# One core, cross-interaction tower: the bias as a row of the other-field products, and late matmul banks moved one group on

## Chip, cores, metric

One core of one Trainium2 chip. The metric is device time in microseconds of one launch. Before the change: median 154.79 us of three runs (154.69 to 155.46).

## What is computed

For each of 512 samples, 26 table rows of 32 numbers are gathered (`e[b, field, k]`). A two-layer cross-interaction network follows, summed over k, then a small multilayer perceptron:

```python
def _cin_layer(x_prev, x0, W, b):
    return jnp.einsum('bik,bjk,hij->bhk', x_prev, x0, W) + b[None, :, None]
x1 = _cin_layer(inputs, inputs, W1, b1)
x2 = _cin_layer(x1, inputs, W2, b2)
z = jnp.sum(jnp.concatenate([x1, x2], axis=1), axis=-1)
h = relu(concat([z, dense_ctx]) @ W_top1 + b_top1)
h = relu(h @ W_top2 + b_top2)
y = h @ W_top3
```

## The kernel before, in words

**Moments instead of layers.** Since only the sum over k is wanted, the kernel never forms x1 for each k. The 26 fields are split into two halves c = 0, 1 of C = 13. For each sample VectorE writes into `feat` the 91 products of two fields of one half (PAIRS), zeros up to row 96 (LIN), and the 13 fields themselves (rows 96 to 108, so ROWS = 109). `diag` holds the 26 fields and a column of ones. TensorE multiplies the two (L961) and gets all products of three fields, all products of two and all sums of one, summed over k: the moments. ScalarE copies them out of PSUM (L420, L421) into `mom_x` (a half's rows against the other half's fields and the ones), `mom_s` (against the half's own fields) and, with L428 and L437, `mom_l` (cross terms of two fields and sums of single fields, packed in four groups of 32 rows, XG = 4).

**Coefficients, once, at the start.** W1 and W2 are turned into coefficient tables: `own` matmuls (L882) into `coef`, whose last column of CW = 183 is the bias term; `other` matmuls (L895), ten banks through three PSUM banks, which VectorE adds into `coef` with `add_other` (L809); TensorE transposes from `turn` (L937), which ScalarE copies into `coef_x`, `coef_s`, `w1T`, `crossT` and `bsumT` (L452). `bsum` holds the bias column of `coef` (L837).

**Tiles.** The batch is four tiles of 128 samples. `moments(t)` runs eight groups of eight samples, n = 0 to 3 for half 0 and n = 4 to 7 for half 1, through two PSUM slots. `contract(t)` (L991) then sums coefficients times moments into `z_ps`: 26 `x_terms`, the z1 terms (2 with `w1T`, 4 with `crossT`), 13 `s_terms` and one with `bsumT`. The perceptron of tile t-1 (L1046, L1060, L1069) is threaded between the groups of tile t.

**The order.** Each engine runs a fixed order written out by hand. In tile 0, TensorE still has start-up work between its groups: the last two `other` banks stand behind groups 0 and 1, twelve transposes (banks 2, 3, 4 of `turn`) behind group 3, one more behind group 5, and the rest ahead of and inside `contract(0)`. A group of half c needs `s_pairs[c]`, which VectorE raises from `products_of` (L737), in half 1 once after the first eight samples and once after the rest. The transposes of bank 2 need all ten `add_other`. On VectorE, tile 0 runs: transpose the rows of half 0, store, products, `add_other` 0 to 4, half 1's fields and diagonals, `add_other` 5 to 9, half 1's products, `bsum`, `fold`. The banks from 6 on reuse PSUM that groups wrote, so L935 waits for ScalarE's copies of group 6.

**The gather.** GpSimd issues 88 indirect DMAs (L399), 22 for a tile, 13 of them for half 0. Four small tables come another way, with one-hot matmuls: VectorE's `match`, `split`, `place` and `choose` for j = 0 to 3 (L597 to L623).

The lines that say most of the order around the change:

```python
if t == 0 and n < 2:
    other(2 * OTHER_HALF - 2 + n)
if t == 0 and n == CHUNKS - 1:
    turn(FIRST, EARLY - 1)
if t == 0 and n == CHUNKS + 1:
    turn(EARLY - 1, EARLY)
```

Of the kernel before, what the change touches and what calls it, by code (L numbers as in the profile page):

```python
# [14 lines left out]
def dlrm_cin_tower(nc, dense_ctx, ids, tables, w_top1, b_top1, w_top2, b_top2, w_top3, w1, b1, w2, b2, out):  # L15
    P = 128
# [27 lines left out]
    EXT = 2 * C - 1  # L44
    CW = 2 * PAIRS + 1
    XG = -(-C // QUADS)
    CROSS = C * C
# [27 lines left out]
    with ExitStack() as ctx:  # L75
# [21 lines left out]
        coef_s = sb("coef_s", [P, C, P])  # L97
        coef_x = sb("coef_x", [PAIRS, 2, C, P])
        startup = feat[:, 1].rearrange("p c b r -> p (c b r)")
# [5 lines left out]
        cross_l = sb("cross_l", [P, XG * QUADS, 32])  # L105
        bsum = sb("bsum", [P, P])
        bsumT = sb("bsumT", [P, P])
        w1T = sb("w1T", [PAIRS, 2, P])
        crossT = sb("crossT", [P, XG, P])
# [102 lines left out]
        s_other = sem("s_other")  # L212
        s_bsum = sem("s_bsum")
        s_fold = sem("s_fold")
# [50 lines left out]
        turn_banks = []  # L265
        turn_banks.append(([w1s[:, c * PAIRS:(c + 1) * PAIRS] for c in range(2)], PAIRS, flat(w1T[:, :, :])))
        turn_banks.append(([cross_l[:, g * QUADS:(g + 1) * QUADS, :].rearrange("m j i -> m (j i)")
                            for g in range(XG)], P, flat(crossT[:, :, :])))
        for c in range(2):
            for l0 in range(0, C, PER_BANK):  # L270
                l1 = min(l0 + PER_BANK, C)
                turn_banks.append(([coef[:, (1 - c) * C + l, c * PAIRS:(c + 1) * PAIRS] for l in range(l0, l1)], PAIRS,
                                   flat(coef_x[:, c, l0:l1, :])))
        for l0 in range(0, C, PER_BANK):
            l1 = min(l0 + PER_BANK, C)
            turn_banks.append(([stack[:, l].rearrange("h c r -> h (c r)") for l in range(l0, l1)], P,
                               flat(coef_s[:, l0:l1, :])))
        turn_banks.append(([bsum[:, :]], P, bsumT[:, :]))

# [64 lines left out]

        LINS = QUADS + 2

# [6 lines left out]
        early_ps = [z_ps, fields_ps, *h_ps]  # L353
        turn_ps = ring[2:4] + [*h_ps, z_ps, h_ps[0]] + [h_ps[1], h_ps[0], *ring[0:2]] + [*ring[2:4], *h_ps, ring[0]]
        assert len(turn_ps) == len(turn_banks)
# [48 lines left out]
        def _(act):  # L404
            for ap in (cross_l[:, :, :], bsum[:, :], mom_l[:, :, :], feat[:, 0, :, :, PAIRS:LIN]):
                last = nc.scalar.memzero(ap)
# [17 lines left out]
            def copy_lin(t, j):  # L424

                act.wait_ge(s_mom, GROUPS * t + CHUNKS)
                n = len(range(j, C, QUADS))
                nc.scalar.copy(mom_l[32 * j:32 * j + C, 0:n, :],  # L428
                               mom_x[LIN:ROWS, 0, OTHER[0] + j:C + 1:QUADS, :]).then_inc(s_lin, 1)

            def copy_ones(t, c):

                act.wait_ge(s_mom, GROUPS * t + CHUNKS * (c + 1))
                q = 32 * (1 + c)

                act.wait_ge(s_lin, LINS * t + QUADS + c)
                nc.scalar.copy(mom_l[q:q + C, XG - 1, :], mom_x[LIN:ROWS, c, ONES[c], :]).then_inc(s_lin, 1)  # L437

# [89 lines left out]
            for t in range(TILES):  # L528
                if t == 1:
                    copy_turned(LATE, len(turn_banks))  # L530
                    act.wait_ge(s_bias_z, 1)
                    act.wait_ge(s_top, 64)
                if t >= 1:
                    copy_z(t - 1, 0)
                    copy_z(t - 1, 1)
                for n in range(GROUPS):
                    copy_moments(t, n)
                    if t == 0 and n == CHUNKS - 1:
                        copy_turned(FIRST, EARLY - 1)
# [12 lines left out]
                for c in range(2):  # L552
                    copy_ones(t, c)
            copy_z(LAST, 0)
# [6 lines left out]
        def _(dve):  # L561
# [3 lines left out]
            for q in range(QUADS):  # L565
                last = nc.vector.memset(mask[q * K:(q + 1) * K, q:q + 1], 1.0)
            last.then_inc(s_mask, 1)
            nc.vector.memset(dense_sb, 1.0).then_inc(s_ones, 1)
            dve.wait_ge(s_mask, 2)
# [59 lines left out]
            place(0)  # L629
            match(2)  # L630
            place(1)
            choose(0)
            split(2)
            match(3)
            choose(1)
            split(3)
            place(2)
            place(3)
            choose(2)
            dve.wait_ge(s_w1, 16)  # L640
# [8 lines left out]
            for d in range(ND):  # L649
                for i0, i1 in ((0, C - d), (C - d, C)):  # L650
                    if i0 == i1:
                        continue
                    j0 = (i0 + d) % C
                    dst = w1s[:, 0:2 * PAIRS].rearrange("m (c r) -> m c r", c=2)[:, :, d * C + i0:d * C + i1]
# [11 lines left out]
            for c in range(2):  # L666
# [3 lines left out]
            dve.wait_ge(s_clear, 1)  # L670
            nc.vector.tensor_copy(cross_l[:, 0:C, 0:C],
                                  cross[:, 0, WRAP:WRAP + C, :].rearrange("m i l -> m l i")).then_inc(s_w1s, 1)
            dve.wait_ge(s_bias, 32)
            nc.vector.tensor_scalar(bias_z[:, :], bias_in[:, :], float(K), None, ALU.mult).then_inc(s_bias_z, 1)
            nc.vector.tensor_copy(w1s[:, 2 * PAIRS:CW], bias_in[:, 0:1]).then_inc(s_w1s, 1)

            def fields_of(t, c):
# [4 lines left out]
                if t == 1 and c == 0:  # L682

                    dve.wait_ge(s_other_pe, len(other_banks))
                    ones_of(1)
                    nc.vector.memset(feat[:, 1, :, :, PAIRS:LIN], 0.0).then_inc(s_gap, 1)
                if t >= 2 and c == 0:
# [90 lines left out]
            def add_other(n):  # L778
# [5 lines left out]
                got = other_ps[n % 3][:, 0:cnt * CROSS].rearrange("h (f u l) -> h f u l", f=cnt, u=C)  # L784
                table = coef[:, (1 - c) * C:(2 - c) * C, c * PAIRS:(c + 1) * PAIRS].rearrange("h l r -> h r l")

# [29 lines left out]
            def fold():  # L816
                rows = lambda c: coef[:, c * C:(c + 1) * C, c * PAIRS:c * PAIRS + HALF]
                for c in range(2):
# [4 lines left out]
                for n, blocks in enumerate(fold_rounds):  # L823
                    if n >= 1:
                        dve.wait_ge(s_fold, n + 1)
                    for x, y, from1, to1, from2, to2 in blocks:
                        src, dst = found[:, x:], sums[:, y:]
                        src = bass.AP(src.tensor, src.offset, [list(src.ap[0]), [C * CW + PAIRS, 2], from1, from2])
                        dst = bass.AP(dst.tensor, dst.offset, [list(dst.ap[0]), [HALF, 2], to1, to2])
# [3 lines left out]
            features_of(0)  # L833
            dve.wait_ge(s_clear, 1)
            for c in range(2):
                q = 32 * (1 + c)
                last = nc.vector.tensor_copy(bsum[:, q:q + C], coef[:, c * C:(c + 1) * C, 2 * PAIRS])  # L837
            last.then_inc(s_bsum, 1)
            fold()
# [6 lines left out]
        def _(pe):  # L846
# [73 lines left out]
            def turn(first, end):  # L920

                for n in range(first, end):
# [3 lines left out]
                    if n < FIRST:  # L926

                        pe.wait_ge(s_own, len(own_banks) - 3 + n)
                    if n == 1:
                        pe.wait_ge(s_w1s, 5)  # L930
# [9 lines left out]
            def moments(t):  # L940
# [5 lines left out]
                for n in range(GROUPS):  # L946
# [31 lines left out]
            def contract(t):  # L978

                if t >= 1:  # L980

                    pe.wait_ge(s_z, 2 * t)
                x_terms = [[(coef_x[:, c, l, :], mom_x[0:PAIRS, c, OTHER[c] + l, :]) for l in range(C)]
                           for c in range(2)]
# [21 lines left out]
                if t == 0:  # L1006
                    pe.wait_ge(s_bsum, 1)
                    pe.wait_ge(s_fold, FOLDS)
# [121 lines left out]
```

## Time and profile before

| What | Value |
|---|---|
| median of three runs | 154.79 us |
| the profiled execution's own time | 154.76 us |
| its span, first to last instruction | 153.0 us |
| TensorE (PE) busy | 145.2 us, 95% |
| VectorE (DVE) busy | 87.6 us |
| ScalarE (ACT) busy | 80.4 us |
| GpSimd (POOL) busy | 84.8 us |
| share of PE in the chain that ended last | 79% |

The span leaves out 1.76 us of the execution's own time. A float32 matmul shows as two records on PE, a transpose as one. PEld is the weight load, which overlaps PE. Times in a row are microseconds from the span's start; a row of the grouped view ends with the idle time ahead of the group and what ended it.

### The profile page before, as it was taken

The numbers are of one execution on the slowest core, as the hardware profiler recorded it, in microseconds if no ns is written. First come the engines' busy times: TensorE is split into PE (matmuls) and PEld (weight loads), VectorE is DVE, ScalarE is ACT, GpSimd is POOL, SyncE is SP. The second block draws the span as 40 slices with busy tenths as digits, with TensorE's granted clock in tenths as the row PEclk, the third lists the DMA queues.
The fourth block names the chain that finished last, engine by engine and source line by source line (L and its number), as shares of the span: only waits on it lengthen the run. The fifth ranks groups of instructions, "written<-read, shape, count | busy, mean of one in ns | idle before, by whom it ended". The sixth has DMA issues, their size and how long they took to land.

```text
span 153.0 us, 3279 instructions
## 1 busy us (share of the span) xinstructions
PE 145.2 (95%) x1292; PEld 136.6 (89%) x1292; DVE 87.6 (57%) x209; ACT 80.4 (53%) x176; POOL 84.8 (55%) x95
## 2 busy tenths in 40 slices
PE   6679999996999999999999999999999999999984
PEld 5433899996999999999999999999999999999972
DVE  4799839999999998950097088107908810000020
ACT  8545979624278964046499004649900464880032
POOL 3777777777777777777777777777750000000000
PEclk9999999999999999999999999999999999999999
DMA  3797700100110111001100100110010000000000
GB/s 79 182 290 254 226 13 13 15 13 16 18 14 17 15 13 17 13 13 13 17 13 13 17 13 13 17 15 14 14 17 0 0 0 4 0 0 6 0 0 1
DMA packets 6459, 5.39 MB, mean 35 GB/s; under 512 B 3494, under 2 KB 5914, under 8 KB 6316
## 3 DMA queue, kind: packets, MB, share of 16 engines
q1 hardware_dynamic: 3628, 3.74, 8.3%
q0 software_dynamic: 2816, 1.45, 6.2%
q8 instruction: 10, 0.16, 0.4%
q14 instruction: 5, 0.04, 0.1%
HBM read 5.18 MB, written 0.00 MB: 34 GB/s over the span
## 4 chain that ended last, share of the span: by engine, by line
PE 79%; DVE 13%; ACT 4%; issue 2%; POOL 0%; DVEq 0%; POOLq 0%
PE ring_ps L961 32%; PE z_ps L991 26%; PE h_ps L1046 4%; DVE coef L809 4%; PE h_ps L1060 4%; PE ring_ps L882 3%; ACT diag L472 2%; DVE diag L623 2%; PE h_ps L937 2%; DVE mom L597 1%; PE z_ps L849 1%; PE ring_ps L1060 1%; PE h_ps L1069 1%; PE ring_ps L937 1%; DVE diag L722 1%
## 5 line engine op out<-in xcount | busy, mean ns | idle before, releaser
L399 POOL DMA_INDIRECT rows_sb<-in_tbl_dram,ids_sb x88 | 84.0, 954 | 28.2 <-issue 26.5
L961 PE MATMUL ring_ps<-diag,feat 128*109 128x108 f32 x512 | 52.2, 260 | 0.0
L961 PEld LDWEIGHTS ring_ps<-diag,feat 128*109 128x109 f32 x512 | 50.7, 176 | 0.9 <-issue 0.7
L737 DVE TENSOR_TENSOR feat<-fields_ps,feat 128x2912 f32<-128x2912 f32 (+2 forms) x12 | 25.8, 2174 | 0.2
L420 ACT COPY mom<-ring_ps 109x448 f32<-109x448 f32 x32 | 17.0, 532 | 15.9 <-PE ring_ps L961 15.2
L991 PE MATMUL z_ps<-mom,coef_x 91*128 91x128 f32 x208 | 23.9, 275 | 0.0
L991 PEld LDWEIGHTS z_ps<-mom,coef_x 91*128 91x128 f32 x208 | 23.5, 192 | 0.0
L703 DVE STREAM_TRANSPOSE fields_ps<-rows_sb 128x416 f32<-128x416 f32 (+2 forms) x12 | 4.7, 421 | 27.9 <-DMA rows_sb<-in_tbl_dram,ids_sb 20.6
L750 DVE TENSOR_TENSOR h_sb<-h_ps,dense_h 128x512 f32<-128x512 f32 (+1 forms) x5 | 2.9, 585 | 26.8 <-PE h_ps L1046 26.8
L421 ACT COPY mom<-ring_ps 64x416 f32<-64x416 f32 x32 | 15.9, 498 | 0.2
L444 ACT ACTIVATE z_sb<-z_ps,bias_z 128x128 f32<-128x128 f32 x7 | 2.2, 364 | 22.5 <-PE z_ps L991 22.5
L722 DVE TENSOR_TENSOR diag<-fields_ps,mask 128x416 f32<-128x416 f32 (+2 forms) x11 | 13.8, 1255 | 0.1
L991 PE MATMUL z_ps<-mom,coef_s 128*128 128x128 f32 x104 | 12.3, 275 | 0.0
L991 PEld LDWEIGHTS z_ps<-mom,coef_s 128*128 128x128 f32 x104 | 11.9, 192 | 0.0
L882 PE MATMUL ring_ps<-w1s,feat 128*128 128x183 f32 x52 | 9.1, 320 | 0.0
L809 DVE TENSOR_TENSOR coef<-coef,h_ps 128x273 f32<-128x273 f32 (+8 forms) x28 | 8.3, 341 | 1.0
L428 ACT COPY mom_l<-mom 13x384 f32<-13x384 f32 (+1 forms) x16 | 8.5, 534 | 0.3
L882 PEld LDWEIGHTS ring_ps<-w1s,feat 128*128 128x128 f32 x52 | 8.2, 190 | 0.2 <-ACT feat L463 0.2
L1046 PE MATMUL h_ps<-z_sb,wt 128*128 128x128 f32 x64 | 7.8, 276 | 0.0
L1046 PEld LDWEIGHTS h_ps<-z_sb,wt 128*128 128x128 f32 x64 | 7.5, 192 | 0.0
L523 ACT COPY coef<-ring_ps 128x366 f32<-128x366 f32 (+1 forms) x14 | 6.0, 450 | 2.8 <-PE ring_ps L882 2.8
L480 ACT ACTIVATE h_sb<-h_sb 128x512 f32<-128x512 f32 (+1 forms) x5 | 2.7, 544 | 6.4 <-DVE h_sb L750 6.4
(131 smaller groups left out, 166.6 us busy)
## 6 DMA issues: line engine op xcount, KB each, us to landing
feat<-in_L_rec_W_dram SPq DMA_DIRECT2D x1, 1664.0 KB
rows_sb<-in_tbl_dram,ids_sb POOLq DMA_INDIRECT x88, 2.4
wt<-in_W_top_dram SPq DMA_DIRECT2D x2, 512.0 KB
diag<-in_tbl_dram SPq DMA_DIRECT2D x4, 112.0 KB
w_sb<-in_L_rec_W_dram SPq DMA_DIRECT2D x1, 338.0 KB, 3.5
diag<-in_tbl_dram SPq DMA_DIRECT2D x4, 13.0 KB
ids_sb<-in_ids_dram SPq DMA_DIRECT2D x1, 52.0 KB, 2.2
dense_in<-in_dense_ctx_dram SPq DMA_DIRECT2D x1, 32.0 KB
```

The source lines that it names most:

```text
L399: nc.gpsimd.indirect_dma_start(rows_sb[:, t, f * K:(f + 1) * K], None, tables[f], bass.IndirectOffsetOnAxis(ap=ids_sb[:, t, f:f + 1], axis ...
L420: nc.scalar.copy(samples(mom_x[:, c]), src[0:ROWS, x0:x0 + C + 1])
L421: nc.scalar.copy(samples(mom_s[c * HALF:(c + 1) * HALF]), src[0:HALF, COL[c]:COL[c] + C]).then_inc(s_mom, 1)
L428: nc.scalar.copy(mom_l[32 * j:32 * j + C, 0:n, :], mom_x[LIN:ROWS, 0, OTHER[0] + j:C + 1:QUADS, :]).then_inc(s_lin, 1)
L722: nc.vector.tensor_tensor(diag[:, t % 2, bs, COL[c]:COL[c] + C, :], fields[:, :, bs].rearrange("p f b -> p b f").unsqueeze(3).to_broadcast ...
L737: nc.vector.tensor_tensor(dst, one.unsqueeze(2).to_broadcast([P, (g1 - g0) * CHUNK, ND, C]), two, ALU.mult).then_inc(s_pairs[c], g1 - g0)
L809: last = nc.vector.tensor_tensor(dst, dst, src, ALU.add)
L882: last = nc.tensor.matmul(ring[n % 4][:, k * CW:(k + 1) * CW], w2T[:, f, :], w1s[:, :], start=True, stop=True)
L961: last = nc.tensor.matmul(into[0:ROWS, b, 0:COLS * QUADS], feat[:, t % 2, c, s, 0:ROWS], diag[:, t % 2, s].rearrange("p l q -> p (l q)"), ...
L991: last = nc.tensor.matmul(z_at(t, n), w, m, start=(start and k == 0), stop=(stop and k == len(terms) - 1), skip_group_check=True)
L1046: last = nc.tensor.matmul(h1_at(t, m), wt1[:, k, m * P:(m + 1) * P], z_sb[:, k, :], start=(k == 0 and m in firsts), stop=(k == 1), skip_gr ...
L1060: last = nc.tensor.matmul(h2_at(t, m), wt2[:, k, m * P:(m + 1) * P], h1_sb[:, k, :], start=(k == 0 and (m == 0 or t == LAST)), stop=(k == ...
```

## The change

The bias gets a row of its own. `feat` row 91 becomes 1.0, so row 91 of `mom_x` against the other half's fields is the sum of each field over k; `w1s` carries the bias in a column behind each half's 91 products (PB = 92, CW = 184), so the `own` matmuls leave the bias coefficient where the transposes into `coef_x` take it along. `bsum`, `bsumT`, their zeroing, their transpose and their matmul go. The last of the 13 cross columns moves beside the column of ones: `w1z` (new, two copies on VectorE) carries it in rows 96 to 108 of half 0, and ScalarE's `copy_last` puts the matching moments there. So `cross_l`, `crossT` and `mom_l` shrink from four groups to three, and two `copy_ones` a tile become one `copy_last`.

Three orders change besides: on VectorE the steps of the four small tables run as match, split, place, choose; on TensorE the last two `other` banks stand behind groups 1 and 2; and the twelve transposes of banks 2 to 4 stand behind group 4 (with ScalarE's copies of them). VectorE also sets row 91 of `feat` with a memset, early for tile 0 and before tile 1.

```diff
@@ sizes
+    PB = PAIRS + 1
+    CW = 2 * PB
-    XG = -(-C // QUADS)
+    XG = -(-(C - 1) // QUADS)
@@ turn_banks
-        turn_banks.append(([w1s[:, c * PAIRS:(c + 1) * PAIRS] for c in range(2)], PAIRS, flat(w1T[:, :, :])))
+        turn_banks.append(([w1z[:, c] for c in range(2)], ROWS, flat(w1T[:, :, :])))
...
-        turn_banks.append(([bsum[:, :]], P, bsumT[:, :]))
@@ scalar
-            for ap in (cross_l[:, :, :], bsum[:, :], mom_l[:, :, :], feat[:, 0, :, :, PAIRS:LIN]):
+            for ap in (cross_l[:, :, :], w1z[:, :, PAIRS:ROWS], mom_l[:, :, :], feat[:, 0, :, :, PB:LIN]):
...
-            def copy_ones(t, c):
...
-                nc.scalar.copy(mom_l[q:q + C, XG - 1, :], mom_x[LIN:ROWS, c, ONES[c], :]).then_inc(s_lin, 1)
+            def copy_last(t):
...
+                nc.scalar.copy(mom_x[LIN:ROWS, 0, ONES[0], :],
+                               mom_x[LIN:ROWS, 0, OTHER[0] + C - 1, :]).then_inc(s_lin, 1)
...
-                    if t == 0 and n == CHUNKS - 1:
+                    if t == 0 and n == CHUNKS:
                         copy_turned(FIRST, EARLY - 1)
@@ vector
+            nc.vector.memset(feat[:, 0, :, :, PAIRS], 1.0)
             nc.vector.memset(dense_sb, 1.0).then_inc(s_ones, 1)
...
             place(0)
-            match(2)
-            place(1)
             choose(0)
-            split(2)
-            match(3)
-            choose(1)
-            split(3)
-            place(2)
-            place(3)
-            choose(2)
+            for j in range(2, NH):
+                match(j)
+                split(j)
+                place(j - 1)
+                choose(j - 1)
+            place(NH - 1)
...
-            nc.vector.tensor_copy(w1s[:, 2 * PAIRS:CW], bias_in[:, 0:1]).then_inc(s_w1s, 1)
+            nc.vector.tensor_copy(w1s[:, PAIRS:CW:PB], bias_in[:, 0:1].to_broadcast([P, 2])).then_inc(s_w1s, 1)
+            nc.vector.tensor_copy(w1z[:, 0, LIN:ROWS], by_l[:, C - 1])
+            nc.vector.tensor_copy(w1z[:, :, 0:PAIRS],
+                                  w1s[:, :].rearrange("m (c r) -> m c r", c=2)[:, :, 0:PAIRS]).then_inc(s_w1z, 1)
...
-                    nc.vector.memset(feat[:, 1, :, :, PAIRS:LIN], 0.0).then_inc(s_gap, 1)
+                    nc.vector.memset(feat[:, 1, :, :, PB:LIN], 0.0)
+                    nc.vector.memset(feat[:, 1, :, :, PAIRS], 1.0).then_inc(s_gap, 1)
...
-                last = nc.vector.tensor_copy(bsum[:, q:q + C], coef[:, c * C:(c + 1) * C, 2 * PAIRS])
-            last.then_inc(s_bsum, 1)
@@ tensor
-                    if t == 0 and n < 2:
-                        other(2 * OTHER_HALF - 2 + n)
-                    if t == 0 and n == CHUNKS - 1:
+                    if t == 0 and 1 <= n <= 2:
+                        other(2 * OTHER_HALF - 3 + n)
+                    if t == 0 and n == CHUNKS:
                         turn(FIRST, EARLY - 1)
...
-                z1_terms = [(w1T[:, c, :], mom_x[0:PAIRS, c, ONES[c], :]) for c in range(2)]
+                z1_terms = [(w1T[0:n, c, :], mom_x[0:n, c, ONES[c], :]) for c, n in ((0, ROWS), (1, PAIRS))]
...
-                add(1, s_terms + [(bsumT[:, :], mom_l[:, XG - 1, :])], False, True).then_inc(s_z_pe, 1)
+                add(1, s_terms, False, True).then_inc(s_z_pe, 1)
```

## Rows read from the trace of the kernel before

**Rows 1.** The page: the chain that ended last, by engine, and the clock.
```profile
PE 79%; DVE 13%; ACT 4%; issue 2%; POOL 0%; DVEq 0%; POOLq 0%
...
PEclk9999999999999999999999999999999999999999
```
**Rows 2.** The chain in order of time: start us, us, what ran.
```profile
81.70 10.29 PE z_ps L991 x92
91.99 1.53 PE ring_ps L961 x16
...
118.85 1.53 PE ring_ps L961 x16
```
**Rows 3.** Groups of instructions by form: shapes and count, busy us, mean ns.
```profile
L991 PE MATMUL z_ps<-mom,coef_x 91*128 91x128 f32 x208 | 23.9, 275 | 0.0
...
L737 DVE TENSOR_TENSOR feat<-fields_ps,feat 128x728 f32<-128x728 f32 x4 | 3.7, 916 | 0.1
...
L991 PE MATMUL z_ps<-mom_l,crossT 128*128 128x128 f32 x24 | 3.2, 275 | 0.0
```
**Rows 4.** VectorE in order of time, tile 0: start us, us, line, what.
```profile
21.68 0.63 DVE L703 STREAM_TRANSPOSE fields_ps<-rows_sb 128x416 f32<-128x416 f32 x1 [2.88 <-DMA rows_sb<-in_tbl_dram,ids_sb]
...
35.03 1.45 DVE L722 TENSOR_TENSOR diag<-fields_ps,mask 128x1248 f32<-128x1248 f32 x1
...
41.13 1.28 DVE L809 TENSOR_TENSOR coef<-coef,z_ps 128x273 f32<-128x273 f32 x2
42.55 0.67 DVE L809 TENSOR_TENSOR coef<-coef,h_ps 128x91 f32<-128x91 f32 x2
...
43.51 3.26 DVE L737 TENSOR_TENSOR feat<-fields_ps,feat 128x728 f32<-128x728 f32 x2
```
**Rows 5.** TensorE in order of time, 34 to 41 us: group 0, then the eighth `other` bank.
```profile
35.03 1.69 PE L961 MATMUL ring_ps<-diag,feat 128*109 128x108 f32 x16
37.93 1.13 PE L895 MATMUL z_ps<-cross,feat 128*128 128x169 f32 x6 [1.21 <-DVE coef L809]
```
**Rows 6.** The chain in order of time, tile 0: transposes, group 4, group 5, one transpose.
```profile
43.96 0.87 PE h_ps L937 x8
44.83 0.44 PE z_ps L937 x4
45.27 1.53 PE ring_ps L961 x16
...
46.82 1.78 PE ring_ps L961 x16
48.60 0.11 PE h_ps L937
```
**Rows 7.** ScalarE in order of time: copies of groups 4 to 6, of transposes.
```profile
45.77 0.60 ACT L452 COPY coef_x<-z_ps 91x512 f32<-91x512 f32 x1
46.84 0.53 ACT L420 COPY mom<-ring_ps 109x448 f32<-109x448 f32 x1 [0.46 <-PE ring_ps L961]
...
51.06 0.50 ACT L421 COPY mom<-ring_ps 64x416 f32<-64x416 f32 x1
...
54.55 0.76 ACT L452 COPY coef_x<-ring_ps 91x512 f32<-91x512 f32 x2
```
**Rows 8.** GpSimd in order of time: three issues of the gather.
```profile
12.49 1.15 POOL L399 DMA_INDIRECT rows_sb<-in_tbl_dram,ids_sb  x1 [0.30 <-issue]
...
17.85 0.94 POOL L399 DMA_INDIRECT rows_sb<-in_tbl_dram,ids_sb  x1 [0.30 <-issue]
19.10 0.94 POOL L399 DMA_INDIRECT rows_sb<-in_tbl_dram,ids_sb  x1 [0.30 <-issue]
```
**Rows 9.** VectorE in order of time: first diagonals of half 1, tiles 2 and 3.
```profile
88.92 0.59 DVE L722 TENSOR_TENSOR diag<-fields_ps,mask 128x416 f32<-128x416 f32 x1
...
115.70 0.59 DVE L722 TENSOR_TENSOR diag<-fields_ps,mask 128x416 f32<-128x416 f32 x1
```

**Rows 10.** One stretch of start-up: its length, PE busy (instructions), granted clock, DMA.
```profile
8.80:10.50 1.70, 0.68 (x11) 1.00 0.91 313
```

More of the change, by code:

```diff
@@ L44, in dlrm_cin_tower @@
     EXT = 2 * C - 1
-    CW = 2 * PAIRS + 1
-    XG = -(-C // QUADS)
+    PB = PAIRS + 1
+    CW = 2 * PB
+    XG = -(-(C - 1) // QUADS)
     CROSS = C * C
@@ L97, in dlrm_cin_tower @@
         coef_s = sb("coef_s", [P, C, P])
-        coef_x = sb("coef_x", [PAIRS, 2, C, P])
+        coef_x = sb("coef_x", [PB, 2, C, P])
         startup = feat[:, 1].rearrange("p c b r -> p (c b r)")
@@ L105, in dlrm_cin_tower @@
         cross_l = sb("cross_l", [P, XG * QUADS, 32])
-        bsum = sb("bsum", [P, P])
-        bsumT = sb("bsumT", [P, P])
-        w1T = sb("w1T", [PAIRS, 2, P])
+        w1z = sb("w1z", [P, 2, ROWS])
+        w1T = sb("w1T", [ROWS, 2, P])
         crossT = sb("crossT", [P, XG, P])
@@ L212, in dlrm_cin_tower @@
         s_other = sem("s_other")
-        s_bsum = sem("s_bsum")
+        s_w1z = sem("s_w1z")
         s_fold = sem("s_fold")
@@ L271, in dlrm_cin_tower @@
                 l1 = min(l0 + PER_BANK, C)
-                turn_banks.append(([coef[:, (1 - c) * C + l, c * PAIRS:(c + 1) * PAIRS] for l in range(l0, l1)], PAIRS,
+                turn_banks.append(([coef[:, (1 - c) * C + l, c * PB:(c + 1) * PB] for l in range(l0, l1)], PB,
                                    flat(coef_x[:, c, l0:l1, :])))
@@ L342, in dlrm_cin_tower @@
         FOLDS = 1 + len(fold_rounds)
-        LINS = QUADS + 2
+        LINS = QUADS + 1
         GROUPS = 2 * CHUNKS
@@ L353, in dlrm_cin_tower @@
         early_ps = [z_ps, fields_ps, *h_ps]
-        turn_ps = ring[2:4] + [*h_ps, z_ps, h_ps[0]] + [h_ps[1], h_ps[0], *ring[0:2]] + [*ring[2:4], *h_ps, ring[0]]
+        turn_ps = ring[2:4] + [*h_ps, z_ps, h_ps[0]] + [h_ps[1], h_ps[0], *ring[0:2]] + [*ring[2:4], *h_ps]
         assert len(turn_ps) == len(turn_banks)
@@ L426, in copy_lin @@
                 act.wait_ge(s_mom, GROUPS * t + CHUNKS)
-                n = len(range(j, C, QUADS))
-                nc.scalar.copy(mom_l[32 * j:32 * j + C, 0:n, :],
-                               mom_x[LIN:ROWS, 0, OTHER[0] + j:C + 1:QUADS, :]).then_inc(s_lin, 1)
-            def copy_ones(t, c):
-                act.wait_ge(s_mom, GROUPS * t + CHUNKS * (c + 1))
-                q = 32 * (1 + c)
-                act.wait_ge(s_lin, LINS * t + QUADS + c)
-                nc.scalar.copy(mom_l[q:q + C, XG - 1, :], mom_x[LIN:ROWS, c, ONES[c], :]).then_inc(s_lin, 1)
+                nc.scalar.copy(mom_l[32 * j:32 * j + C, :, :],
+                               mom_x[LIN:ROWS, 0, OTHER[0] + j:OTHER[0] + C - 1:QUADS, :]).then_inc(s_lin, 1)
+            def copy_last(t):
+                act.wait_ge(s_mom, GROUPS * t + CHUNKS)
+                nc.scalar.copy(mom_x[LIN:ROWS, 0, ONES[0], :],
+                               mom_x[LIN:ROWS, 0, OTHER[0] + C - 1, :]).then_inc(s_lin, 1)
             def copy_z(t, n):
@@ L551, in _ @@
                     copy_turned(EARLY, LATE)
-                for c in range(2):
-                    copy_ones(t, c)
+                copy_last(t)
             copy_z(LAST, 0)
@@ L653, in _ @@
                     j0 = (i0 + d) % C
-                    dst = w1s[:, 0:2 * PAIRS].rearrange("m (c r) -> m c r", c=2)[:, :, d * C + i0:d * C + i1]
+                    dst = w1s[:, :].rearrange("m (c r) -> m c r", c=2)[:, :, d * C + i0:d * C + i1]
                     if d == 0:
@@ L670, in _ @@
             dve.wait_ge(s_clear, 1)
-            nc.vector.tensor_copy(cross_l[:, 0:C, 0:C],
-                                  cross[:, 0, WRAP:WRAP + C, :].rearrange("m i l -> m l i")).then_inc(s_w1s, 1)
+            by_l = cross[:, 0, WRAP:WRAP + C, :].rearrange("m i l -> m l i")
+            nc.vector.tensor_copy(cross_l[:, 0:C - 1, 0:C], by_l[:, 0:C - 1]).then_inc(s_w1s, 1)
             dve.wait_ge(s_bias, 32)
             nc.vector.tensor_scalar(bias_z[:, :], bias_in[:, :], float(K), None, ALU.mult).then_inc(s_bias_z, 1)
-            nc.vector.tensor_copy(w1s[:, 2 * PAIRS:CW], bias_in[:, 0:1]).then_inc(s_w1s, 1)
+            nc.vector.tensor_copy(w1s[:, PAIRS:CW:PB], bias_in[:, 0:1].to_broadcast([P, 2])).then_inc(s_w1s, 1)
+            nc.vector.tensor_copy(w1z[:, 0, LIN:ROWS], by_l[:, C - 1])
+            nc.vector.tensor_copy(w1z[:, :, 0:PAIRS],
+                                  w1s[:, :].rearrange("m (c r) -> m c r", c=2)[:, :, 0:PAIRS]).then_inc(s_w1z, 1)
             def fields_of(t, c):
@@ L784, in add_other @@
                 got = other_ps[n % 3][:, 0:cnt * CROSS].rearrange("h (f u l) -> h f u l", f=cnt, u=C)
-                table = coef[:, (1 - c) * C:(2 - c) * C, c * PAIRS:(c + 1) * PAIRS].rearrange("h l r -> h r l")
+                table = coef[:, (1 - c) * C:(2 - c) * C, c * PB:c * PB + PAIRS].rearrange("h l r -> h r l")
                 def at(r, f_cnt, d_step, d_cnt):
@@ L816, in fold @@
             def fold():
-                rows = lambda c: coef[:, c * C:(c + 1) * C, c * PAIRS:c * PAIRS + HALF]
+                rows = lambda c: coef[:, c * C:(c + 1) * C, c * PB:c * PB + HALF]
                 for c in range(2):
@@ L827, in fold @@
                         src, dst = found[:, x:], sums[:, y:]
-                        src = bass.AP(src.tensor, src.offset, [list(src.ap[0]), [C * CW + PAIRS, 2], from1, from2])
+                        src = bass.AP(src.tensor, src.offset, [list(src.ap[0]), [C * CW + PB, 2], from1, from2])
                         dst = bass.AP(dst.tensor, dst.offset, [list(dst.ap[0]), [HALF, 2], to1, to2])
@@ L833, in _ @@
             features_of(0)
-            dve.wait_ge(s_clear, 1)
-            for c in range(2):
-                q = 32 * (1 + c)
-                last = nc.vector.tensor_copy(bsum[:, q:q + C], coef[:, c * C:(c + 1) * C, 2 * PAIRS])
-            last.then_inc(s_bsum, 1)
             fold()
@@ L928, in turn @@
                         pe.wait_ge(s_own, len(own_banks) - 3 + n)
+                    if n == 0:
+                        pe.wait_ge(s_w1z, 1)
                     if n == 1:
@@ L982, in contract @@
                     pe.wait_ge(s_z, 2 * t)
-                x_terms = [[(coef_x[:, c, l, :], mom_x[0:PAIRS, c, OTHER[c] + l, :]) for l in range(C)]
+                x_terms = [[(coef_x[:, c, l, :], mom_x[0:PB, c, OTHER[c] + l, :]) for l in range(C)]
                            for c in range(2)]
                 s_terms = [(coef_s[:, l, :], mom_s[:, l, :]) for l in range(C)]
-                z1_terms = [(w1T[:, c, :], mom_x[0:PAIRS, c, ONES[c], :]) for c in range(2)]
+                z1_terms = [(w1T[0:n, c, :], mom_x[0:n, c, ONES[c], :]) for c, n in ((0, ROWS), (1, PAIRS))]
                 z1_terms += [(crossT[:, g, :], mom_l[:, g, :]) for g in range(XG)]
@@ L1006, in contract @@
                 if t == 0:
-                    pe.wait_ge(s_bsum, 1)
                     pe.wait_ge(s_fold, FOLDS)
```

## The prediction

> **What bounds the kernel now.** I read the chain that ended last first: 79% of it is PE, and the granted clock is full in all 40 slices [rows 1]. A matmul taken out of PE's stream in the steady part therefore comes off the time, as long as PE is never waiting. In tiles 1 to 3 it isn't: the chain there is unbroken PE, one contraction of 92 records after another [rows 2].
>
> Next I asked what could make PE wait once it is earlier. GpSimd issues the gather one DMA after the other, and VectorE gets the rows of tile 3 so late that the first diagonals are done at 115.70 + 0.59 = 116.29 us [rows 9], while PE begins the tile at 118.85 [rows 2]. That is a cushion of 2.56 us; tile 2 has 91.99 - 89.51 = 2.48 [rows 2, 9]. The change may bring PE forward by less than that without meeting the gather.
>
> Tile 0 is different, and the placing of banks only acts there. VectorE sits idle 2.88 us until the last of 13 gathered rows lands, starts at 21.68 and is never idle again up to 46.77, the end of half 1's products [rows 4]. PE stands still 1.21 us between group 0 and the eighth `other` bank, waiting for an `add_other` [rows 5]. But that hole isn't worth its length: group 5 starts at 46.82, 0.02 us after PE ran out of work, because VectorE's products end just then [rows 4, 6]. So two things meet at 46.8 us: PE's work, and VectorE's chain from the gather. Whoever removes PE's hole alone gains nothing; whoever moves PE work behind 46.8 loses it.
>
> **The change, part by part.**
>
> *Matmuls out of each tile.* One `crossT` term and the `bsumT` term go: two matmuls, four records. The 92 records of a contraction take 10.29 us, 0.112 each [rows 2]; the mean of 275 ns in the groups is latency, not pace [rows 3]. 4 x 0.112 = 0.447 us a tile, 1.79 us over four tiles, all on the path. TensorE's count of rows (92 for 91) changes nothing, since terms of 91 and of 128 rows have one mean [rows 3]. For the pace the Trainium skill, TensorE: Matmul & The Clock Gate, section Back-to-back issue gap, has about 81 ns per matmul at 128 columns; by that the 16 records would be worth 1.30 us (an estimate) and the whole forecast about half a microsecond less of a gain. The trace's 112 ns is of this very stream and is taken.
>
> *Transposes.* The one of `bsum` stands inside `contract(0)` and goes: 0.11 us, by the single transpose at 48.60 [rows 6]. The fourth of `cross_l` goes too, but ahead of group 0, where the hole of rows 5 hides it: nothing.
>
> *Late banks.* I walk tile 0 again. Group 0 ends at 36.72. Group 1 now comes straight behind it; it needs the second part of half 1's diagonals, done at 36.48 [rows 4], so it runs 36.75 to 38.3. `other` bank 8 then takes 1.13 to 39.4, group 2 1.53 to 40.9, bank 9 (one matmul where bank 8 has three) a third of 1.13 to 41.3, group 3 to 42.8. VectorE wants those banks at 41.13 and 42.55 [rows 4], so its chain is not delayed, and not helped either. Group 4 needs the first part of the products: it starts at 43.51 and takes 0.916, so 44.43 [rows 3, 4]. PE stands still from 42.8 to 44.48. A group behind a wait takes 1.78 [rows 6]: group 4 ends at 46.26. Only now come the twelve transposes, 0.87 + 0.44 = 1.31 [rows 6]: 47.57. Group 5, ready since 46.8, starts there and ends at 47.57 + 1.53 = 49.10, against 48.60. So the first loss is 0.50 us: before, the transposes filled the time until the products were there; now they stand behind it and the hole in front of group 4 stays empty.
>
> *ScalarE behind it.* Its copies of three banks (1.55 us, from 44.82 to 46.37 [rows 7]) now follow the copy of group 4, 46.3 to 47.35, so they end at 48.9. With the copy of cross terms (about 0.5) it reaches group 5 at 49.45 instead of 48.63, group 6 at 51.35 instead of 50.52, and ends it at 52.4 instead of 51.56 [rows 7]. The transposes from bank 6 on wait for exactly that (L935). PE is through group 7 at 52.3, so they start at 52.43, not 51.77: 0.66 later. With the 0.25 that the first instructions behind a wait cost (1.78 against 1.53 [rows 6]) it could be 0.91. I take 0.75; the ends are 0.50 (ScalarE in time after all) and 0.91. The copies of banks 6 to 9 ended at 55.31 [rows 7]; 0.8 later that is 56.1, and they are due at 57, behind 13 `x_terms` (26 records, 2.9 us) from 54.1 on: covered, by 0.9.
>
> *ScalarE, otherwise.* Two short copies a tile become one, under PE's 26 `x_terms`; if that cover were gone, a copy less could only help.
>
> *VectorE.* Two `bsum` copies go, a memset of 64 strided elements comes for each buffer, and two copies into `w1z`. They lie where VectorE is idle (before 21.68), or ahead of tile 1, whose cushion before the gather is no smaller than tile 2's. The new order of the small tables is the same work within that idle time. Nothing, if the gather's last row for half 0 still lands at 21.68. If that cover moves, it costs one for one up to 46.8 us and so to the end.
>
> *The gather.* No DMA is added or moved. GpSimd's issues are 0.94 long, but up to 1.15 beside some of VectorE's instructions [rows 8]. The `w1z` copies will run at 18.8 to 19.5, beside the thirteenth issue (19.10), which is the one that matters, and the reordered steps lie beside other issues than before. The bound from rows is one or two issues longer or shorter by 0.21, so -0.4 to +0.4; I take 0, since the small copies of 17.6 to 18.8 left the issue at 17.85 at 0.94 [rows 8].
>
> *Sum.* -1.79 - 0.11 + 0.75 = -1.15 us. The profiled execution took 154.76 (span 153.0), and lies 0.03 under the median; 154.76 - 1.15 = **153.6 us**.
>
> **The rivals.**
>
> *A. Nothing is lost in tile 0* (gain 1.9 or a little more, 152.9 us). For it: PE's 1.21 us hole is really gone. It needs VectorE's products 0.5 us earlier, from a gather that lands earlier, or group 5 held before by something the chain doesn't show. Against it: rows 4 and 6 put the end of the products at 46.77 and group 5 at 46.82.
>
> *B. The last row lands later* (gain 0.2 to 0.75, about 154.3 us). VectorE's chain up to 46.8 shifts by up to 0.4 and ScalarE's hold costs its upper end: 1.90 - 0.91 - 0.4 = 0.6. For it: issues of 1.15 in rows 8. The Trainium skill, SBUF — State Buffer, section SBUF: two separate sides, says that a copy of 32-bit data from SBUF to SBUF on VectorE keeps GpSimd from writing the descriptors of its DMAs while it runs. By that rule the `w1z` copies lengthen the issue by their own length, and this rival is likelier; the trace agrees only in part, as an issue beside four such copies stayed at 0.94.
>
> *C. The clock drops* (slower). PE's hole in front of group 4 would be 1.7 us, longer than the 1.21 of rows 5, behind which the clock stayed full [rows 1]. Were the granted clock halved behind it for group 4, the transposes and group 5 (1.53 + 1.31 + 1.53 = 4.4 us), these would take 4.4 us more: 154.76 - 1.15 + 4.4 = 158.0. It decides from the point where more than 1.15 us of PE's work, at full speed, runs at half clock. The same page on TensorE, Part 1, has a gate between 1.2 and 2.4 GHz set by recent activity, so the mechanism exists; no row here shows its lower level. Against it: from 8.8 to 10.5 us PE is busy 0.68 of 1.70 us, and the granted clock is 1.00, the upper level [rows 10].
>
> *D. The change doesn't take out what it says.* If the bias or the cross term kept its matmul, the gain would be 0.9 less: 154.5. Counting the terms in the diff (5 + 13 instead of 6 + 14) speaks against it.
>
> **How the numbers follow.** About 0.5% (0.77 us) is what a measurement of this kernel can tell from no change. Forecast, gain 0.8 to 1.6 (153.2 to 154.0): 0.56. Rival A: 0.14. Rival B, together with smaller unseen costs that leave less than 0.77: 0.22. C, with any other mishap that costs over 0.77 net: 0.06. D: 0.02. Faster by over 0.5%: 0.56 + 0.14 = 0.70; within: 0.22 + 0.02 = 0.24; slower: 0.06. The range takes in the forecast, A (down to 152.7, with 0.2 of an earlier landing) and most of B: 152.7 to 154.5; outside are C and B's edge.
>
> **What would show it.** Contractions of 88 records and 9.85 us; tiles 1 to 3 shorter by 0.45 each (118.85 - 91.99 = 26.86 us before [rows 2]). In tile 0 no hole behind group 0, one of 1.7 us in front of group 4, released by VectorE's L737; twelve transposes behind group 4; group 5 starting near 47.6; the thirteen transposes from bank 6 near 52.4. VectorE's first transpose at 21.7. Wrong would be: group 5 at 46.8 (A), VectorE's start over 0.3 later (B), a granted clock under full in the slices behind 42 us (C), or a wait of PE for rows in tile 2 or 3.

## The result and the profile after

The changed kernel takes 153.83 us in the median of seven runs (153.53 to 155.10), against 154.73 us before in the same comparison. The ratio is 0.9946, with a 95% interval of 0.9922 to 0.9969: faster by 0.5%, a small gain, but clear of no change. The forecast was 153.6 us, with 152.7 to 154.5 as its range. The profiled execution took 153.56 us (span 151.7), 1.20 us less than the one before, where the sum had 1.15.

The chain that ended last, in order of time, answers to [rows 6] and [rows 2]:

```profile
43.49 0.93 DVE feat L737
44.41 0.04 issue
44.46 1.78 PE ring_ps L958 x16
46.24 0.87 PE h_ps L934 x8
47.11 0.44 PE z_ps L934 x4
47.55 1.53 PE ring_ps L958 x16
49.08 0.11 PE h_ps L934
...
52.27 0.14 issue
52.40 1.05 PE h_ps L934 x8
...
108.22 9.84 PE z_ps L988 x88
118.07 1.53 PE ring_ps L958 x16
```

Read it from the bottom. A contraction has 88 records and takes 9.84 us, 0.45 less than the 10.29 of before. In tile 0 TensorE waits for VectorE's first products (44.41), runs group 4, only then the twelve transposes, and starts group 5 at 47.55 instead of 46.82. The transposes from bank 6 on wait once more and start at 52.40 instead of 51.77. Between the two stands the ScalarE queue, which answers to [rows 7]:

```profile
46.28 0.53 ACT L421 COPY mom<-ring_ps 109x448 f32<-109x448 f32 x1 [1.96 <-PE ring_ps L958]
...
48.31 0.59 ACT L451 COPY coef_x<-z_ps 92x512 f32<-92x512 f32 x1
...
51.76 0.50 ACT L422 COPY mom<-ring_ps 64x416 f32<-64x416 f32 x1
```

The last row ends at 51.76 + 0.50 = 52.26 us, and the transposes follow it at 52.40.

Start-up is where the trace differs from what I had thought. First TensorE, then VectorE (answers to the first row of [rows 4]):

```profile
6.31 1.01 PE L902 MATMUL ring_ps<-mom,diag 125*128 125x512 bf16 x2 [1.01 <-DVE mom L606]
...
8.40 0.63 PE L902 MATMUL ring_ps<-mom 125*128 125x512 bf16 x1
...
20.82 0.42 PE L877 MATMUL ring_ps<-w1s,feat 128*128 128x184 f32 x1
```

```profile
9.07 0.75 DVE L622 SCALAR_TENSOR_TENSOR diag<-mom,vals,ring_ps 128x512 f32<-128x512 f16 x1 [0.92 <-PE ring_ps L902]
...
21.57 0.63 DVE L703 STREAM_TRANSPOSE fields_ps<-rows_sb 128x416 f32<-128x416 f32 x1 [1.45 <-ACT feat L462]
```

The one-hot matmuls (those that fetch the small tables) run at half pace in this execution: six of them stand from 6.31 to 9.04 us, 0.43 apart, where the profile before had 0.22. The granted clock of this stretch is 1.00 in the profile all the same, the upper level. The new order puts `choose` 0 directly behind `place` 0, so VectorE waits 0.92 us for them. The `own` matmuls start at 20.82 us instead of 19.56, and VectorE's start on tile 0, released by the gather before, is here released by ScalarE's last copy of W2, at about the time when the gather lands too. The slack of start-up is used up.

### The profile page after: what moved, and what is told of

Its sections match the earlier page's. It is cut to its first block, busy times and chain, and to the rows that moved or that the text cites. A ratio compares the mean times of both kernels' runs of the same rounds, so it can differ in the third digit from the quotient of the medians.

```text
span 151.7 us, 3231 instructions
## 1 busy us (share of the span) xinstructions
PE 144.3 (95%) x1274; PEld 135.1 (89%) x1274; DVE 87.6 (58%) x211; ACT 77.7 (51%) x171; POOL 84.7 (56%) x95
## 4 chain that ended last, share of the span: by engine, by line
PE 81%; DVE 14%; issue 2%; ACT 1%; POOL 0%; DVEq 0%; POOLq 0%
PE ring_ps L958 29%; PE z_ps L988 25%; PE ring_ps L877 5%; PE h_ps L1042 4%; DVE coef L809 4%; PE h_ps L1056 4%; DVE diag L622 2%; PE h_ps L890 2%; PE ring_ps L902 2%; PE h_ps L934 2%; PE z_ps L844 1%; PE ring_ps L1056 1%; DVE mom L596 1%; PE h_ps L1065 1%; PE ring_ps L934 1%
## 5 line engine op out<-in xcount | busy, mean ns | idle before, releaser
L988 PE MATMUL z_ps<-mom,coef_x 92*128 92x128 f32 x208 | 23.9, 275 | 0.0
L988 PEld LDWEIGHTS z_ps<-mom,coef_x 92*128 92x128 f32 x208 | 23.5, 192 | 0.0
L877 PE MATMUL ring_ps<-w1s,feat 128*128 128x184 f32 x52 | 9.2, 321 | 0.0
L428 ACT COPY mom_l<-mom 13x384 f32<-13x384 f32 x16 | 8.1, 507 | 0.3
L522 ACT COPY coef<-ring_ps 128x368 f32<-128x368 f32 (+1 forms) x14 | 6.0, 450 | 2.6 <-PE ring_ps L877 2.6
L902 PE MATMUL ring_ps<-mom,diag 125*128 125x512 bf16 x16 | 6.0, 464 | 1.0 <-DVE mom L606 1.0
```

Source lines behind the costliest of these rows:

```text
L428: nc.scalar.copy(mom_l[32 * j:32 * j + C, :, :], mom_x[LIN:ROWS, 0, OTHER[0] + j:OTHER[0] + C - 1:QUADS, :]).then_inc(s_lin, 1)
L877: last = nc.tensor.matmul(ring[n % 4][:, k * CW:(k + 1) * CW], w2T[:, f, :], w1s[:, :], start=True, stop=True)
L902: last = nc.tensor.matmul(ring[j][:, :], pieces[x][0:TP, j, u * P:(u + 1) * P], hot[0:TP, j, u, :], start=(u == 0 and x == 0), stop=(u == ...
L988: last = nc.tensor.matmul(z_at(t, n), w, m, start=(start and k == 0), stop=(stop and k == len(terms) - 1), skip_group_check=True)
```

## Experiments

All ratios below are to the kernel before, in the same comparison.

**1. The transposes back behind group 3.**

```diff
-                    if t == 0 and n == CHUNKS:
+                    if t == 0 and n == CHUNKS - 1:
                         turn(FIRST, EARLY - 1)
```

(and the same for ScalarE's copies of them)

> The changed kernel with the twelve transposes of banks 2 to 4 (and ScalarE's copies of them) back behind group 3. Theory (they now stand behind the wait for VectorE's products, and ScalarE's copies hold up the transposes from bank 6 on): group 5 starts at 46.8 us instead of 47.55, the transposes from bank 6 on at about 51.8 instead of 52.40, and the time falls by 0.65 us to about 152.9 us (153.2 by the median of the changed kernel). Rival (the place of the transposes is free, and what is missing of 1.9 us is elsewhere): 153.6 to 153.8 us, unchanged.

Measured: 153.29 us (152.86 to 153.67), ratio 0.9889 (0.9861 to 0.9916). The median fell by 0.54 us, near the 153.2 that was expected of it; the fastest run, 152.86, is where the transposes' 0.65 us would put the changed kernel's profiled execution. The profiled run was the slowest of the six, 153.67, and says why in three rows, two of GpSimd and one of VectorE:

```profile
16.35 1.39 POOL L400 DMA_INDIRECT rows_sb<-in_tbl_dram,ids_sb  x1 [0.30 <-issue]
18.04 1.62 POOL L400 DMA_INDIRECT rows_sb<-in_tbl_dram,ids_sb  x1 [0.30 <-issue]
```

```profile
22.43 0.63 DVE L703 STREAM_TRANSPOSE fields_ps<-rows_sb 128x416 f32<-128x416 f32 x1 [2.32 <-DMA rows_sb<-in_tbl_dram,ids_sb]
```

The eleventh issue of the gather took 1.39 us instead of 1.04, the twelfth 1.62 instead of 0.94. The thirteenth began at 19.96 instead of 18.94, and VectorE 0.86 us later than in the changed kernel. Group 5 begins at 47.64, released by VectorE's products and not by the transposes: TensorE had nothing to do for 0.51 us before it.

**2. The two order changes of TensorE alone, on the kernel before.**

```diff
-                    if t == 0 and n < 2:
-                        other(2 * OTHER_HALF - 2 + n)
-                    if t == 0 and n == CHUNKS - 1:
+                    if t == 0 and 1 <= n <= 2:
+                        other(2 * OTHER_HALF - 3 + n)
+                    if t == 0 and n == CHUNKS:
                         turn(FIRST, EARLY - 1)
```

> The kernel before with nothing but the two order changes on TensorE: the last two other banks behind groups 1 and 2, the twelve transposes behind group 4. Theory: the hole behind group 0 goes and one of over 1 us comes in front of group 4; group 5 at about 47.5 us; 0.65 us slower than before, 155.4 us. Rival (VectorE's wait-bound hole of 1.21 us was worth something): faster than 154.7, down to 153.6 us.

Measured: 155.52 us (155.46 to 156.32, twelve runs), ratio 1.0054 (1.0034 to 1.0074), 0.85 us slower than before. The hole behind group 0 is gone, one of 1.56 us in front of group 4 is there, and group 5 starts at 47.68, the transposes from bank 6 on at 52.62. This is the loss of tile 0 by itself.

**3. The old order of the small tables in the changed kernel.** VectorE's match, split, place and choose as before, nothing else.

> The changed kernel with VectorE's old order of the four small tables (match 2 and place 1 ahead of choose 0, place 3 ahead of choose 2). Theory: start-up is hidden behind the gather, whose last row for half 0 lets VectorE start at 21.6 us; the time stays at 153.6 to 153.8 us, though the own matmuls may start up to 1 us earlier than 20.8, and the slowest runs (155.1 in the changed kernel) should be rarer. Rival (the new order costs in most runs, by making VectorE wait for the first one-hot matmuls): 153.3 us or less as the median.

Measured: 153.53 us (153.47 to 153.84), ratio 0.9914 (0.9888 to 0.9940). Its fast end is that of the changed kernel; most of the scatter above it is gone, 0.30 us in the median. The intervals of the two ratios overlap (the changed kernel has 0.9922 to 0.9969), so the size of this gain is uncertain. The median lies between the theory and the rival as I had put them. In the profiled execution the one-hot matmuls ran at half pace here too, yet the thirteenth issue began at 19.09 and VectorE at 21.59, waiting for the gather and not for ScalarE. So half pace did no harm in this execution of the old order.

**4. The bias part alone, all three orders as before.**

> The changed kernel with all three orders as before: only the bias row, the last cross column beside the ones, and what they take away. Theory: 16 records of matmuls and one transpose less, nothing lost in tile 0: 1.9 us faster than before, 152.8 us, the same as with the transposes alone put back. Rival (moving the two other banks is worth its hole of 1.21 us): clearly slower than the kernel with the transposes alone put back.

Measured: 152.84 us (152.72 to 153.69), ratio 0.9867 (0.9841 to 0.9892), 1.83 us faster than before, where the sum had 1.90 for the two matmuls a tile and the one transpose. Against experiment 3 the order of the banks costs 0.69. Its profiled run was the odd one of seven, 153.69, again with a late gather (here 1.13 us for the tenth issue and 1.61 for the eleventh, VectorE's start at 22.46).

**5 and 6. Five matmuls of the identity in TensorE's idle time of 5.2 to 6.3 us,** in the changed kernel and in that of experiment 1:

```diff
+            for n in range(5):
+                nc.tensor.matmul(z_ps[:, 0:P], ident[:, :], ident[:, :], start=True, stop=True)
```

> The changed kernel with five matmuls of the identity more on TensorE, in the idle time between the index matmuls and the first one-hot matmuls (5.2 to 6.3 us). Theory (in the changed kernel the one-hot matmuls of 6.3 to 9.4 us run at half pace, choose 0 now waits for them, TensorE's start-up comes 1.3 us later and some runs lose by it): the one-hot matmuls start 0.22 us apart instead of 0.43, the own matmuls start at about 19.8 instead of 20.8 us, median 153.5 us and the spread of the changed kernel (153.53 to 155.1) gone but for runs with a late gather. Rival (the pace isn't set by the idle time ahead, or the scatter has another cause): half pace stays, median 153.8 us and the same spread.

> The same five matmuls in the kernel with the transposes put back behind group 3 (153.29 us, 152.86 to 153.67). Theory: full pace, median 152.8 us, as with all orders put back. Rival: 153.3 us and the same spread.

Measured: 153.84 us (153.39 to 154.29) and 153.39 us (153.11 to 153.57). Both profiled executions ran the one-hot matmuls at full pace, and no time was won. The `own` matmuls began at 20.43 and 20.45 us: 0.4 earlier than in the changed kernel, but not at the expected 19.8. That full pace came from the five matmuls isn't shown: of the twelve profiled executions without them, before and after included, six were at full pace too. But the profiled execution of the first, at full pace, is also its slowest run (154.29), so my explanation of the scatter by the half pace alone falls. The two traces suggest another one: at full pace the thirteenth issue begins at 19.58 and 19.59 us, and VectorE at 22.07 and 22.08. These are GpSimd's issues of the changed kernel with the five matmuls, in order of time:

```profile
11.12 1.15 POOL L400 DMA_INDIRECT rows_sb<-in_tbl_dram,ids_sb  x1 [0.30 <-issue]
12.57 1.07 POOL L400 DMA_INDIRECT rows_sb<-in_tbl_dram,ids_sb  x1 [0.30 <-issue]
13.95 1.15 POOL L400 DMA_INDIRECT rows_sb<-in_tbl_dram,ids_sb  x1 [0.30 <-issue]
15.41 1.19 POOL L400 DMA_INDIRECT rows_sb<-in_tbl_dram,ids_sb  x1 [0.30 <-issue]
...
18.16 1.12 POOL L400 DMA_INDIRECT rows_sb<-in_tbl_dram,ids_sb  x1 [0.31 <-issue]
19.58 0.96 POOL L400 DMA_INDIRECT rows_sb<-in_tbl_dram,ids_sb  x1 [0.30 <-issue]
```

Five issues took over 1.05 us, against one in the same stretch of the changed kernel's own profile (1.08 at 13.71; the rest 0.94 to 1.04) and three in the old order of experiment 3 (1.08, 1.15 and 1.09 at 11.11, 12.49 and 13.95). VectorE's steps stand about 0.4 us earlier here than in the changed kernel's profile, and I take it that more of them meet an issue; no run tests that by itself.

**7 and 8. Half 1's products of tile 0 in three instructions,** with the bias part alone and in the kernel of experiment 3:

```diff
                 products_of(t, 1, 0, 1)
-                products_of(t, 1, 1, CHUNKS)
+                if t == 0:
+                    products_of(t, 1, 1, 2)
+                products_of(t, 1, 2 if t == 0 else 1, CHUNKS)
```

> The kernel with the bias part alone and all orders as before, and VectorE's products of half 1 of tile 0 in three instructions (groups 4, 5, 6 and 7) instead of two. Theory (group 5 waits for VectorE's products at 46.8 us, TensorE having run out of work before): group 5 starts right behind group 4 at about 46.1 us, 0.7 us less, 152.1 us. Rival (TensorE's own work is what ends at 46.8): 152.8 us.

> The same three products in the kernel with the new places of the banks (153.53 us). Theory (there TensorE is never waiting between group 4 and group 5, since twelve transposes stand between them): no gain, 153.5 us; the split only pays where the transposes stand ahead of group 4. Rival: a gain as in the other kernel, 152.8 us.

Measured: 152.54 us (152.44 to 152.78), ratio 0.9848 (0.9825 to 0.9871), and 153.65 us (153.59 to 153.67). The second is as expected, no gain behind transposes. The first gains 0.30 instead of 0.7 (the intervals overlap, but the trace bears it out), because I had overlooked my own finding: TensorE's work ends at 46.8 too. The chain shows groups 4 and 5 in one piece, straight behind the transposes:

```profile
43.89 0.87 PE h_ps L939 x8
44.76 0.44 PE z_ps L939 x4
45.20 3.06 PE ring_ps L963 x32
48.26 0.11 PE h_ps L939
```

Group 5 ends at 48.26, where it ended at 48.60 before. What is won is mostly the slower start behind a wait: 16 records take 1.53 us in a stream and 1.78 behind a wait. To win more, the hole behind group 0 has to go as well.

**9. All three: bias part, `other` banks behind groups 1 and 2, transposes behind group 3, products in three.**

> The changed kernel with the transposes back behind group 3 and the old order of the small tables, the two other banks still behind groups 1 and 2, and VectorE's products of half 1 of tile 0 in three instructions. Theory (with the transposes alone back, TensorE and VectorE both end at 46.8 us only because the hole behind group 0 is also gone and TensorE is then waiting; the split lets it go on): group 5 starts right behind group 4 at about 46.1 us, the transposes from bank 6 on at about 50.9, 0.6 to 0.9 us below the kernel with the bias part alone (152.84): 152.1 us. Rival (the place of the other banks is worth nothing even then): 152.5 us, as in the kernel with the other banks at their old places.

Measured: 152.50 us (152.43 to 152.68, four runs), ratio 0.9853 (0.9839 to 0.9867): not the 152.1 of the theory, but the rival's figure. Yet tile 0 was faster, as TensorE's rows show: the transpose behind group 5 starts at 47.82 (48.10 in experiment 7), although VectorE's start behind the gather came 0.19 later. And tile 3 began at 116.62, not 116.88. (The 0.43 us that the expectation of experiment 10 names compares two views: in an unbroken stream the chain puts the same group about 0.17 us later than TensorE's rows do. Like against like, the lead is 0.26 at this point and 0.20 in the next rows.) The gain is lost in tile 3, where VectorE, late by the gather, gets to the perceptron's sum only at 121.86. TensorE here, TensorE in experiment 7, then VectorE here:

```profile
118.21 1.97 PE L1047 MATMUL h_ps<-z_sb,wt 128*128 128x128 f32 x16
120.02 3.23 PE L963 MATMUL ring_ps<-diag,feat 128*109 128x108 f32 x32
123.40 2.02 PE L1061 MATMUL h_ps<-h_sb,wt 128*128 128x128 f32 x16 [0.16 <-ACT h_sb L479]
```

```profile
118.41 1.97 PE L1047 MATMUL h_ps<-z_sb,wt 128*128 128x128 f32 x16
120.22 3.23 PE L963 MATMUL ring_ps<-diag,feat 128*109 128x108 f32 x32
123.28 1.97 PE L1061 MATMUL h_ps<-h_sb,wt 128*128 128x128 f32 x16
```

```profile
118.68 3.26 DVE L740 TENSOR_TENSOR feat<-fields_ps,feat 128x728 f32<-128x728 f32 x2
121.86 0.68 DVE L753 TENSOR_TENSOR h_sb<-h_ps,dense_h 128x512 f32<-128x512 f32 x1
```

The second layer, L1061, waits for the sum and begins at 123.40, against 123.28 without a wait in experiment 7: a lead of 0.20 us has become a lag.

**10. The same, with that sum ahead of the second part of half 1's products.**

```diff
                     products_of(t, 1, 1, 2)
+                else:
+                    add_dense(t - 1)
...
                 features_of(t)
-                add_dense(t - 1)
```

> The kernel with the transposes back behind group 3, the old order of the small tables, the other banks behind groups 1 and 2 and three products (152.50 us), and VectorE's sum for the perceptron's first layer ahead of the second part of half 1's products instead of behind all of them. Theory (in tile 3 VectorE, late by the gather, reaches this sum at 121.86 us though TensorE had it ready at 120.0; TensorE's second layer waits for it until 123.40, which gives back the 0.43 us by which tile 3 began earlier): the second layer starts at about 123.0, 152.1 us. Rival (the missing 0.4 us is elsewhere): 152.5 us, unchanged.

Measured: 152.19 us (152.03 to 152.32), ratio 0.9841 (0.9828 to 0.9854). The second layer begins at 122.96, without a wait. This is the fastest version, 2.5 us under the kernel before. The same edit on top of experiment 7 wasn't run. In experiment 7's trace the second layer doesn't wait for the sum, so it should win nothing there by itself, but that is argued from one trace.

**11 and 12. Extra work on VectorE beside the gather's late issues,** in the kernel of experiment 4, behind `choose` 3; five of the first line or four of the second, into spare memory:

```diff
+                nc.vector.tensor_scalar(spare[k], index[:, k % 3], ROUND, ROUND, ALU.add, ALU.subtract)
```

```diff
+                nc.vector.tensor_tensor(spare[k], index[:, k % 3], index[:, 3], ALU.subtract)
```

> The kernel with the bias part alone, and five more instructions on VectorE behind choose 3 (16.7 to 17.8 us), of the form of place's first one (one float16 source, a constant: 128x512), into spare memory. Theory (such an instruction lengthens the issue of the gather that it meets, by 0.1 to 0.2 us, and the thirteenth issue sets VectorE's start): one or two issues from 16.6 us on longer than 0.94 us, the thirteenth at 19.3 to 19.5 instead of 19.1 us, VectorE's start and the time later by the same 0.2 to 0.4 us: 153.1 us. Rival (the issues' lengths scatter by themselves): 152.84 us, issues of 0.94.

> The control for the run with five single-source instructions: four tensor_tensor instructions of the same size and about the same total time in the same place. Theory (only single-source instructions on SBUF keep GpSimd waiting): issues from 16.6 us on stay at 0.94 to 0.96 us, 152.84 us. Rival (any VectorE work does it, or the later start of the own matmuls costs by itself): as slow as the run with the single-source ones.

Measured: 153.40 us (152.63 to 154.05), ratio 0.9909 (0.9888 to 0.9930), and 154.25 us (153.01 to 154.89), ratio 0.9952 (0.9925 to 0.9979); experiment 4 had 0.9867 (0.9841 to 0.9892). The control, expected to cost nothing, was the slower of the two in the median, so the theory about the form of the instruction fails. That more of VectorE's work here costs time is clear for the control; for the other the interval touches that of experiment 4. The `own` matmuls began later too (19.78 and 20.68 us, against 19.54), which was part of the rival; but in both profiled executions it was the gather that released VectorE. In the control's profile one issue took 2.40 us:

```profile
16.68 0.94 POOL L403 DMA_INDIRECT rows_sb<-in_tbl_dram,ids_sb  x1 [0.30 <-issue]
17.92 2.40 POOL L403 DMA_INDIRECT rows_sb<-in_tbl_dram,ids_sb  x1 [0.30 <-issue]
20.63 0.95 POOL L403 DMA_INDIRECT rows_sb<-in_tbl_dram,ids_sb  x1 [0.31 <-issue]
```

VectorE began at 23.07 us there, and the run took 154.28. With the five single-source ones the issues at 16.59 and 18.21 took 1.32 and 1.22, VectorE began at 22.14, and the run took 154.05: 0.5 through tile 0, and more in tile 3, where the later gather held the perceptron's sum until 123.22 and the second layer until 124.77. What makes an issue that begins between 16.3 and 18.1 us take 1.6 or 2.4 us in some executions and 0.94 in others is still open: experiment 4 had 1.61 and experiment 1 had 1.62 without any extra instruction.

## Why the prediction was right

**Matmuls out of each tile: right.** 88 records in 9.84 us, 0.45 a tile; the bias part alone brings 1.83 of 1.90 us. The pace of the trace, 112 ns a record, was the one to take. The estimate from the 81 ns of the Trainium skill (TensorE: Matmul & The Clock Gate, section Back-to-back issue gap), 1.30 us for these terms, was too low for this float32 stream.

**Late banks: right, in place and size.** No hole behind group 0, group 4 at 44.46 (44.48 in the text), group 5 at 47.55 (47.57), the transposes from bank 6 on at 52.40 (52.43). The trace has 0.63 us more at this point where I took 0.75; alone, in experiment 2, the order costs 0.85, and between experiments 3 and 4 it is 0.69. All lie within the bounds of 0.50 and 0.91. (1.79 + 0.11 - 0.63 is 1.27, and the profiled gain is 1.20; the other 0.07 isn't explained.) That moving the `other` banks wins nothing by itself was argued, and experiment 1's trace bears it out: with the transposes back, group 5 waits for VectorE's products. No run moves these banks alone. Together with the three products they brought tile 0 forward by 0.28 us, but not the time (experiment 9, 152.50 against 152.54), until the sum of the perceptron moved as well (experiment 10, 152.19).

**VectorE's order of the small tables: mis-sized.** It was put at nothing, on the condition that the gather lands as before, and that term is the weak one of the sum. The profiled execution kept the condition and came out at 153.56, within 0.05 of the sum. The median lies 0.27 higher, and the old order brings it back by 0.30 (experiment 3). So a cost of about 0.3 us is likely, with the reserve that the two intervals overlap. The forecast came within 0.23 us of the median because this term is small, not because it was worked out. By which way it comes in the slower runs isn't shown, since they have no profile. Two ways were seen in profiled ones. At half pace ScalarE's W2 copies end at 21.5 us, as late as the gather. At full pace, in experiments 5 and 6, the thirteenth issue comes at 19.58, 0.5 us later than in the old order (19.09).

**Rival B** had the right mechanism as an addition: a later thirteenth issue shifts VectorE's whole chain and the end with it. Among profiled executions VectorE's start of 21.57 went with 153.56 us, and 22.07, with the same banks and tables, with 154.29 (0.50 at the start, and 0.19 more where VectorE waits again, at 34.15 us, for rows of half 1). It named the `w1z` copies as the culprit, and they are not: in the changed kernel they ran at 19.80 to 20.12, when that issue (from 18.94, 0.96 us long) was all but over, and in experiments 5 and 11 they ran into the start of it (19.40 to 19.72 beside an issue from 19.58; 19.55 to 19.88 beside one from 19.73) and it still took 0.96 and 0.95. Of the rule in the Trainium skill, SBUF — State Buffer, section SBUF: two separate sides, that GpSimd is kept from writing descriptors during certain copies, the runs bear out at most that issues are longer where VectorE has more work beside them. They don't bear out that it is one form of it: the control, with two sources in SBUF, had the slower median, and the `w1z` copies lengthened nothing. The control tests only my own theory, since the same section of the Trainium skill also names instructions with two sources in SBUF, beside a GpSimd instruction that reads SBUF.

**Rival C, the clock:** didn't occur. TensorE's wait in front of group 4 was 1.1 us, not 1.7, because group 0 started 0.9 us later, behind the late `own` matmuls. The granted clock stayed full in all slices. In experiment 3, with the old order of the tables, the wait was 1.79 us, as long as the rival wanted it, and the granted clock was 1.00 behind it too.

## What to carry to other kernels

Ahead of moving work into a hole, find what ends last behind the hole. Here two engines met at one point, and twelve transposes moved to the far side of it cost 0.7 us, while TensorE's busy share read 95% before and after. That an engine is idle doesn't make the order of its short steps free when they run beside a queue of DMA issues: look at what the steps do to the length of each issue. And a gain at one engine stops at the next late resource; experiments 9 and 10 show both the stop and the edit that removes it.

## What was not expected of the hardware

The one-hot matmuls ran at half pace in some executions and at full pace in others, behind an idle time of about 1 us, with a granted clock of 1.00 (the upper level) in the profile of that stretch: 512 columns took 0.43 us from one to the next instead of 0.22, until about 9 us, in experiments 1 and 2 until after 10. The length of the idle time doesn't decide it: 1.20 us came before half pace in experiment 10, 1.19 before full pace in experiment 9. With the idle time filled by other matmuls both profiled executions ran at full pace, but in one of these the fillers took 2.29 us for what took 1.72 in the other, and delayed the one-hot matmuls to 7.22 us. In that one the slow stretch was moved, not avoided. What sets the pace is open. An indirect DMA's issue on GpSimd, 0.94 us in 68 of the 88 cases of the profile before, took up to 2.40.
